# Attention output merged for two heads at once, high and low halves added by VectorE first, and two buffers for the raw K

**Profile.** How to read it: one execution, slowest core, us unless ns; L and a number is a source line. 1 busy time by engine, 2 the same in 40 slices (tenths; PEclk the granted TensorE clock), 3 DMA queues, 4 the chain that set the end, 5 groups by cost and what they waited for, 6 DMA issues and landing times. The chain is left out here.

```text
span 1368.8 us, 25143 instructions
## 1 busy us (share of the span) xinstructions
PE 1309.9 (96%) x9324; PEld 1127.9 (82%) x9324; DVE 888.4 (65%) x1333; ACT 868.1 (63%) x1701; POOL 972.4 (71%) x1141
## 2 busy tenths in 40 slices
PE   5899999999999999999999999999999999799977
PEld 5788888888888888888888888888888888668855
DVE  3566567656765677667765776567657766657655
ACT  3677666666666766776667666666766667456521
POOL 4877887689777976697768876887689676226433
PEclk9999999999999999999999999999999999899878
DMA  4010000000001011010000000000000003000000
GB/s 130 17 39 13 17 1 9 9 17 1 9 1 39 1 39 32 25 47 1 9 9 17 1 9 9 17 1 9 9 1 2 1 2 107 2 0 1 1 0 16
DMA packets 24904, 22.98 MB, mean 17 GB/s; under 512 B 4432, under 2 KB 24528, under 8 KB 24784
## 3 DMA queue, kind: packets, MB, share of 16 engines
q1 hardware_dynamic: 24784, 21.38, 5.1%
HBM read 20.85 MB, written 0.52 MB: 16 GB/s over the span
## 5 line engine op out<-in xcount | busy, mean ns | idle before, releaser
L762 DVE TENSOR_REDUCE negm<-psS 128x1 f32<-128x1024 f32 x256 | 311.6, 1218 | 203.1 <-PE psS L421 203.1
L677 ACT ACTIVATE pT_hi<-psT 128x512 fp32r<-128x512 f32 x512 | 291.8, 602 | 237.1 <-PE psT L431 223.4
L768 DVE TENSOR_TENSOR pT_lo<-psT,pT_hi 128x512 fp32r<-128x512 f32 x512 | 330.0, 684 | 110.5 <-ACT pT_hi L677 110.0
L326 POOL TENSOR_TENSOR kT<-kraw,khi 64x512 fp32r<-64x512 f32 x252 | 324.7, 1288 | 0.0
L640 ACT ACTIVATE prob<-psS,negm 128x1024 f32<-128x1024 f32 x256 | 286.2, 1118 | 1.0 <-DVE negm L762 1.0
L431 PE MATMUL psT<-ident,prob 128*128 128x128 f32 x2048 | 268.4, 274 | 2.1 <-DVE pT_lo L768 2.1
L447 PE MATMUL psO<-pT_hi,v 128*128 128x256 f32 x1024 | 268.0, 294 | 2.1 <-DVE pT_lo L768 1.8
L431 PEld LDWEIGHTS psT<-ident,prob 128*128 128x128 f32 x2048 | 233.2, 140 | 36.1 <-issue 10.4
L448 PE MATMUL psO<-pT_lo,v 128*128 128x256 f32 x1024 | 256.4, 283 | 0.0
L320 POOL CAST khi<-kraw 128x512 fp32r<-128x512 f32 x126 | 77.2, 612 | 193.6 <-ACT kraw L650 190.9
L447 PEld LDWEIGHTS psO<-pT_hi,v 128*128 128x128 f32 x1024 | 195.8, 191 | 3.3 <-DVE pT_lo L768 3.1
(11 more groups left out here) (245 smaller groups left out, 1704.2 us busy)
## 6 DMA issues: line engine op xcount, KB each, us to landing
cst<-in_ctx_dram SPq DMA_DIRECT2D x12, 512.0 KB, 3.9
oT<-in_ctx_dram SPq DMA_DIRECT2D x4, 512.0 KB, 5.1
wraw<-in_L_xattn_Wk_dram SPq DMA_DIRECT2D x8, 256.0 KB, 2.7
wraw<-in_L_xattn_Wv_dram SPq DMA_DIRECT2D x8, 256.0 KB, 2.6
wraw<-in_L_xattn_Wq_dram SPq DMA_DIRECT2D x8, 256.0 KB, 2.7
wo<-in_L_xattn_Wo_dram SPq DMA_DIRECT2D x8, 256.0 KB, 2.7
ff_wdn<-in_L_ffn_w_down_dram SPq DMA_DIRECT2D x1, 704.0 KB, 7.5
ff_win<-in_L_ffn_w_gate_dram SPq DMA_DIRECT2D x1, 640.0 KB, 4.4
```

Source lines behind the costliest of these rows:

```text
L326: pool.tensor_tensor(kT[half, m // 2 % KRING, h, 1, :], raw[own, :], khi[own, :].bitcast(F32), ALU.subtract).then_inc(k_split, 1)
L677: act.activation(pT_hi[:, i % PRING, :], psT[:, t % 2, :], ACT.Copy).then_inc(ph_ok, 1)
L762: dve.tensor_reduce(negm[:, g % 2, h, qt, c:c + 1], psS[:, qt, :], AX.X, ALU.max, negate=True)\
L768: dve.tensor_tensor(pT_lo[:, i % PRING, :], psT[:, t % 2, :], pT_hi[:, i % PRING, :].bitcast(F32), ALU.subtract).then_inc(pl_ok, 1)
```

**Starting point.**

| what | value |
|---|---|
| time, median of three runs | 1366.54 us |
| the profiled execution's span | 1368.8 us |
| TensorE matmul / weight load busy | 1309.9 us (96%) / 1127.9 us (82%) |
| VectorE busy | 888.4 us (65%) |
| ScalarE busy | 868.1 us (63%) |
| GpSimd busy | 972.4 us (71%) |
| mean granted TensorE clock | 0.982 |
| from the first to the last `post` | 186.9 to 1183.2 us |

**Task.**

```python
q = (scale * (Q @ Wq + bq)).reshape(bs, q_len, NH, DM)
k = (K @ Wk + bk).reshape(bs, kv_len, NH, DM)
v = (V @ Wv + bv).reshape(bs, kv_len, NH, DM)
a = jax.nn.softmax(jnp.einsum('nlhd,nshd->nhls', q, k), axis=-1)
o = jnp.einsum('nhls,nshd->nlhd', a, v).reshape(bs, q_len, NH * DM)
x = x + o @ Wo + bo
# then a self attention over 256 positions and a quantized feed-forward layer, not touched
```

**Modification.**

`post`, `weigh_out` and `add_out` handle a pair of heads: four calls per group instead of eight. For that ScalarE now copies only the low output out of `psO`, and VectorE adds it to the high output and writes the sum of head `h` into half `h % 2` of the partitions of `oT`. The raw K gets two buffers, and `k_raw` waits for the split before the last one. Of the eight merges of the last group four are left, two in step 14 and two at the end. Two of the four context pieces staged first go through `prob` and no longer `oT`.

```diff
-        kraw = tile("kraw", [P, PIECE])
+        kraw = tile("kraw", [P, 2, PIECE])
-        oT = tile("oT", [P, GH, ORING, S])
+        oT = tile("oT", [P, GH // 2, ORING, S])
+        olow = tile("olow", [HD, S])
...
             def post(g, k, dst):
-                h, qt = k // QT, k % QT
-                wait(pe, oc_ok, STEPS * g + 12 + h + 1)
+                p, qt = k // QT, k % QT
+                wait(pe, oc_ok, STEPS * g + 12 + 2 * p + 2)
                 for c in range(NCH):
-                    last = pe.transpose(dst[:, c * P:(c + 1) * P], oT[:, h, out_slot(g, c), qt * P:(qt + 1) * P],
+                    last = pe.transpose(dst[:, c * P:(c + 1) * P], oT[:, p, out_slot(g, c), qt * P:(qt + 1) * P],
                                         ident[:, :])
...
-                if k < 8 and g >= 1:
+                if k < 4 and g >= 1:
                     post(g - 1, k, psW[:, :])
-                elif k == 8 and g >= 1:
+                elif k == 4 and g >= 1:
                     turn_o(g - 1)
-                elif k == 9 and g >= 1:
+                elif k == 5 and g >= 1:
                     project_o(g - 1)
...
-                elif k >= 13 and g + 1 == GP:
-                    wait(pe, comb, 16 * g + 2 * (2 * (k - 13) - 1) + 1 if k > 13 else 0)
-                    post(g, 2 * (k - 13), psW[:, :])
+                elif k == 14 and g + 1 == GP:
+                    post(g, 0, psW[:, :])
...
             def k_raw(m, src):
                 wait(act, k_ps, m + 1)
-                if m >= FIRST - 1:
-                    wait(act, k_split, 4 * m if m >= FIRST else 4)
-                dst = raw_of[m] if m < FIRST else kraw[:, :]
+                if m >= FIRST:
+                    wait(act, k_split, 4 * (m - 1))
+                dst = raw_of[m] if m < FIRST else kraw[:, m % 2, :]
...
                 wait(act, av_ok, 4 * n + 4)
-                if c == 1:
-                    wait(act, post_ps, 8 * (g - 1) + 2 * h + 2)
-                act.activation(oT[:, h, out_slot(g, c), :], psO[:, 0:S], ACT.Copy).then_inc(oc_ok, 1)
+                wait(act, oc_ok, n)
+                act.activation(olow[:, :], psO[HD:2 * HD, 0:S], ACT.Copy).then_inc(olow_ok, 1)
...
+            def out_sum(n):
+                g, c, h = place(n)
+                half = slice(HD * (h % 2), HD * (h % 2) + HD)
+                wait(dve, olow_ok, n + 1)
+                if c == 1:
+                    wait(dve, post_ps, 4 * (g - 1) + 2 * (h // 2) + 2)
+                dve.tensor_tensor(oT[half, h // 2, out_slot(g, c), :], psO[0:HD, 0:S], olow[:, :], ALU.add)\
+                   .then_inc(oc_ok, 1)
+
             def weigh_out(g, k, src):
...
-                dve.tensor_tensor(oweighed[:, :, :], src.rearrange("p (c d) -> p c d", c=NCH),
-                                  wts[:, h, qt, :].unsqueeze(2).to_broadcast([P, NCH, 2 * HD]), ALU.mult)\
-                   .then_inc(comb, 1)
+                for a in range(2):
+                    own = slice(HD * a, HD * a + HD)
+                    last = dve.tensor_tensor(oweighed[:, :, own], src.rearrange("p (c d) -> p c d", c=NCH)[:, :, own],
+                                             wts[:, 2 * p + a, qt, :].unsqueeze(2).to_broadcast([P, NCH, HD]), ALU.mult)
+                last.then_inc(comb, 1)
...
-                dve.tensor_reduce(on[:, qt, h * HD:(h + 1) * HD],
-                                  oweighed[:, :, :].rearrange("p c (a d) -> p d (c a)", a=2), AX.X, ALU.add)\
-                   .then_inc(comb, 1)
+                dve.tensor_reduce(on[:, qt, p * P:(p + 1) * P], oweighed[:, :, :].rearrange("p c d -> p d c"), AX.X,
+                                  ALU.add).then_inc(comb, 1)
...
+                out_sum(n)
                 if prep_unit(n) is not None:
                     prep_low(prep_unit(n), psW[:, :])
```

More of the change, by code:

```diff
@@ L136, in cross_attention @@
         xn = prob[:, 0, :].rearrange("p (b d) -> p b d", d=D)[:, 0:B * QT, :]
-        staging = [oT[:, i, 0:KPP, :] for i in range(FIRST)]
+        staging = [oT[:, i, 0:KPP, :] if i < 2 else prob[:, i - 1, :].rearrange("p (k d) -> p k d", k=KPP)
+                   for i in range(FIRST)]
         bank_S = [psS[:, a, i:i + 512] for a in range(QT) for i in (0, 512)]
         bank_T = [psT[:, i, :] for i in range(2)]
-        raw_of = [kraw[:, :], oweighed[:, :, :].rearrange("p a d -> p (a d)"),
-                  on[:, :, :].rearrange("p a d -> p (a d)"), kraw[:, :]]
+        raw_of = [kraw[:, 0, :], kraw[:, 1, :], on[:, :, :].rearrange("p a d -> p (a d)"),
+                  oweighed[:, :, :].rearrange("p a d -> p (a d)")]
         s_x, s_bias = sem("s_x"), sem("s_bias")
@@ L159, in cross_attention @@
         o2_ps, o2_ok, y_ps, y_ok = sem("o2_ps"), sem("o2_ok"), sem("y_ps"), sem("y_ok")
+        olow_ok = sem("olow_ok")
         bo_in, bo_ok, part = sem("bo_in"), sem("bo_ok"), sem("part")
@@ L318, in split_piece @@
                 wait(pool, kraw_ok, m + 1)
-                raw = raw_of[m] if m < FIRST else kraw[:, :]
+                raw = raw_of[m] if m < FIRST else kraw[:, m % 2, :]
                 pool.tensor_copy(khi[:, :], raw).then_inc(khi_ok, 1)
@@ L372, in add_out @@
             def add_out(g, k):
-                h, qt = k // QT, k % QT
+                p, qt = k // QT, k % QT
                 if k == 0:
                     wait(pool, o2_ps, g)
-                wait(pool, comb, 16 * g + 2 * k + 1)
+                wait(pool, comb, 8 * g + 2 * k + 1)
                 pool.tensor_tensor(oweighed[:, 0:2, :], oweighed[:, 0:2, :], oweighed[:, 2:4, :], ALU.add)\
                     .then_inc(part, 1)
[L379 to L383, removed]
+                wait(pool, part, k + 1)
+                pool.tensor_tensor(on[:, qt, p * P:(p + 1) * P], oweighed[:, 0, :], oweighed[:, 1, :], ALU.add)\
+                    .then_inc(comb, 1)
             SD, SH = D // 16, P * 16 // D
@@ L397, in _ @@
                                pattern=[[SD, SH]], channel_multiplier=-1).then_inc(tail.masks, 1)
-            for k in range(6):
+            wait(pool, tail.w_in[0], 16)
+            wait(pool, tail.w_in[1], 16)
+            pool.tensor_tensor(tail.w[:, 0, :, :], tail.w[:, 0, :, :], tail.w[:, 1, :, :], ALU.add).then_inc(tail.kv_ok, 1)
+            for k in range(2):
                 add_out(GP - 1, k)
[L400 to L404, removed]
         @block.tensor
@@ L498, in turn_o @@
             def turn_o(g):
-                wait(pe, comb, 16 * (g + 1))
+                wait(pe, comb, 8 * (g + 1))
                 for half in range(2):
@@ L581, in _ @@
                 if n + LEAD < N:
-                    if k < 8 and g >= 1:
-                        wait(pe, comb, 16 * (g - 1) + 2 * k + 1)
-                    elif k == 8 and g >= 1:
+                    if k < 4 and g >= 1:
+                        wait(pe, comb, 8 * (g - 1) + 2 * k + 1)
+                    elif k == 4 and g >= 1:
                         wait(pe, o2_ok, 2 * g)
-                    elif k == 9 and g >= 1:
+                    elif k == 5 and g >= 1:
                         wait(pe, y_ok, g)
@@ L590, in _ @@
                     project_k(n + LEAD, psW[:, :])
-                if g == GP - 1 and k >= 13:
-                    wait(pe, comb, 16 * g + 2 * 2 * (k - 13) + 1)
-                    post(g, 2 * (k - 13) + 1, psW[:, :])
+                if g == GP - 1 and k == 14:
+                    wait(pe, comb, 8 * g + 1)
+                    post(g, 1, psW[:, :])
                 turn(n, 2)
@@ L611, in _ @@
                     turn_ctx(u, cst, psW[:, :])
-            pe.wait_ge(comb, 16 * (GP - 1) + 2 * 5 + 1)
-            post(GP - 1, 6, psW[:, :])
+            pe.wait_ge(comb, 8 * (GP - 1) + 2 * 1 + 1)
+            post(GP - 1, 2, psW[:, :])
             pe.wait_ge(exp_ok, 2 * N)
-            post(GP - 1, 7, bank_S[0])
+            post(GP - 1, 3, bank_S[0])
             pe.wait_ge(tail.kv_ok, 1)
@@ L713, in _ @@
                 c, h = k // GH, k % GH
-                if k == 8 and g >= 1:
+                if k == 4 and g >= 1:
                     o_out(g - 1)
@@ L800, in weigh_end @@
                 wait(dve, rL_ok, g + 1)
-                wait(dve, comb, 16 * g)
+                wait(dve, comb, 8 * g)
                 dve.tensor_tensor(flat4(wts[:, :, :, :]), flat4(edif[:, :, :, :]), wide(rL), ALU.mult).then_inc(wts_ok, 1)
@@ L828, in weigh_out @@
             def weigh_out(g, k, src):
-                h, qt = k // QT, k % QT
-                wait(dve, post_ps, 8 * g + k + 1)
+                p, qt = k // QT, k % QT
+                wait(dve, post_ps, 4 * g + k + 1)
                 if g == last_group:
-                    wait(dve, wts_ok, GP + h)
+                    wait(dve, wts_ok, GP + 2 * p + 1)
                 elif k == 0:
                     wait(dve, wts_ok, g + 1)
-                wait(dve, comb, 16 * g + 2 * k)
-                dve.tensor_tensor(oweighed[:, :, :], src.rearrange("p (c d) -> p c d", c=NCH),
```

(29 more changed lines are left out.)

**Outcome.** The kernel now needs 1.8% less time.

The changed kernel takes 1342.10 us (median, 1340.72 to 1343.44) against 1366.22 us for the kernel before, run beside it: a ratio of 0.9824, 95% interval 0.9809 to 0.9838, so 24.1 us less.

A forecast was written before the change was run, and what follows sets the result against it. The prediction took TensorE to bound the kernel where the change acts, so time follows what it issues in a step. 1366.5 - 17 (merges) - 6 (second raw K buffer) - 3 (last group) = 1340.5 us, between 1332 and 1351 us.

The forecast's parts named there:

- TensorE bounds the loop, the others have slack: Long loop of 128 steps: TensorE busy 96% of the span, nearly without gaps, so time follows what it issues per step.
- 28 merges at 0.6 us, 17 us: Seven groups each lose four of eight `post` calls, four transposes each; about 0.6 us per call, 17 us saved.
- The second buffer for the raw K, 6 us: ScalarE's wait for GpSimd's split, reaching TensorE nine times for 8.2 us, goes; some waiting stays, so 6 us saved.
- The last group, 3 us: Last three steps and end: VectorE's queue releases TensorE; four 690 ns weighings go, GpSimd's adds shrink, one hop added: 3 us.
- The added hop hidden in the loop: VectorE's 64x256 add each step, 0.35 us, stays hidden because the output bank is wanted again only about 5 us later.
- The way to a loss that the prediction priced at 1372 us: VectorE waits for ScalarE's copy each step, delaying maximum and transposes 0.25 us, 32 us over 128 steps; slower: 0.03.
- The sum, 1340.5 us: Whole kernel: 1366.5 less 17, 6 and 3 us gives 1340.5 us; faster by over 0.2% at 0.94.

**Why the prediction was right, and where it was not.**

**The main cause, shown.** Of the 24.1 us, 16.3 by the medians come from merging two heads at once: with the merges changed and one buffer for the raw K the kernel took 1349.24 us against 1365.52 before, and in its profiled execution the steps that hold the dropped merges were 16.9 us shorter together. They come from TensorE, which issues 28 times four transposes fewer in the loop and which waits 28 times less for the bank `psW` to be read. A whole merge's work put back into 28 steps of the changed kernel lengthened these steps by 18.0 us in all (19.0 by the medians), the four transposes alone by 12.1 (13.3), and VectorE's operations alone by 1.6 (4.4). By step: 8.23 us without a merge, 8.66 with the transposes, 8.84 with the whole merge, 8.26 with VectorE's part. The medians of the three lie 1 to 3 us higher; in the loops of the profiled executions such a surplus, 1.5 to 1.6 us, was in the first step of the first group, where nothing was put back and where a stretch ran at a granted clock of 0.50 or 0.51 instead of 1.00.

**TensorE bounds the loop, the others have slack.** Right in the loop. VectorE's busy time rose by 6 us while the kernel lost 24, and 1.8 us of work more on VectorE cost a step 0.03 us. In the last group the slack was not there, see below.

**28 merges at 0.6 us, 17 us.** Right in mechanism and nearly in size. In the steps 0 to 9 of the last seven groups, which hold them, the changed kernel took 16.3 us less, and 16.9 less with one buffer for the raw K. Each dropped merge gives 0.60 to 0.65 us, 0.8 in the group that also prepares the context, and each of the 28 that stay in the loop up to step 13 costs 0.03 to 0.08 us more: the weighing is now two instructions of 418 ns, 0.75 us and not 0.69 together, and the projection of K waits for it. The prediction put the 0.6 us down to what TensorE issues. It is two things, the transposes (0.43 us) and the wait for the weighing (about 0.16 us).

**The second buffer for the raw K, 6 us.** Right. It is worth 7.1 us by the medians and 6.3 by the loop. ScalarE's wait for GpSimd, which held TensorE nine times for 8.2 us, is gone. Step 12 of seven groups had it, behind the step in which GpSimd splits the next group's weights, and twice the first group. As predicted the gain is not the whole wait, since GpSimd's backlog shows later: 0.5 us in the last step of the first group, where TensorE waits for ScalarE's copy of the raw V, and 0.7 us in the step behind it, where it waits for the split of V.

**The last group, 3 us.** This is the term that missed. The prediction held that VectorE's in-order queue releases TensorE there, so that four weighings fewer would count in full, against one more hop. The runs show 0.8 us, and 0.4 in the profiled executions as they stand. Three things make it up.

The merges that were taken out of the steps 13 and 15 gave 1.4 us: step 13 went from 8.28 to 7.52 us, and from the start of step 14 to ScalarE's last copy 14.73 us pass and not 15.37. It is so little because TensorE then waits longer for VectorE's low part of the probabilities. In step 13, before and after:

```profile
1162.32 1.25 PE L431 MATMUL psT<-ident,prob 128*128 128x128 f32 x8 [0.41 <-DVE pT_lo L768]
```

```profile
1137.14 1.25 PE L430 MATMUL psT<-ident,prob 128*128 128x128 f32 x8 [0.98 <-DVE pT_lo L765]
```

Then 0.6 us are lost. After the last product ScalarE's copy now hands on to VectorE's addition, so that 0.98 us pass from the copy's start to the transposes of the merge and not 0.53. From there to the transposes of the merged output it takes 4.47 us, 4.34 before. The end of the last step before the change, from the timeline:

```profile
1181.88 0.38 ACT L739 ACTIVATE oT<-psO 128x256 f32<-128x256 f32 x1 [1.55 <-PE psO L448]
...
1182.41 0.63 PE L494 MATMUL psW<-ident,oT 128*128 128x128 f32 x4 [0.56 <-ACT oT L739]
...
1186.75 0.66 PE L502 MATMUL psW<-ident,on 128*128 128x128 f32 x4 [1.05 <-DVE on L845]
```

The same after it:

```profile
1155.74 0.38 ACT L736 ACTIVATE olow<-psO 64x256 f32<-64x256 f32 x1 [1.55 <-PE psO L447]
...
1156.15 0.42 DVE L832 TENSOR_TENSOR oT<-psO,olow 64x256 f32<-64x256 f32 x1 [0.57 <-ACT olow L736]
1156.72 0.63 PE L493 MATMUL psW<-ident,oT 128*128 128x128 f32 x4 [1.01 <-DVE oT L832]
...
1161.19 1.11 PE L501 MATMUL psW<-ident,on 128*128 128x128 f32 x4 [1.19 <-DVE on L854]
```

With VectorE's addition left out, and with it the low outputs, step 14 to the transposes of the merged output took 19.58 us and not 20.18, so leaving the hop out gains 0.6 us at the end, 0.45 of it between the copy and the transposes of the merge.

The rest is the clock. The four transposes of the merged output take 1.11 us and not 0.66, because the granted clock in their stretch was 0.50, the lower level of 1.2 GHz; it was 0.70 in the same stretch before the change, where it fell during and behind them. The windows, before and then after:

```profile
1186.70:1188.40 1.70, 0.66 (x4) 0.42 (x5) 0.00 (x0) 0.84 (x2) 0.00 (x0) 0.70 0.00 0
```

```profile
1161.10:1163.30 2.20, 1.11 (x4) 0.71 (x5) 0.04 (x1) 0.84 (x2) 0.00 (x0) 0.50 0.00 0
```

This is not shown to come from the change. In the kernel without the addition the same transposes followed the same idle time of 1.19 us and took 0.70 us. In the changed kernel with only VectorE's part of a merge put back they took 0.66 us, and the projection behind them 1.97 us and not 3.75: there the clock was at 1.00 throughout, and the whole stretch from step 14 to the addition into `y` took 23.89 us, against 26.11 in the changed kernel and 25.71 before.

**The added hop hidden in the loop.** Right, though the addition takes 0.42 us where the prediction estimated 0.35. Without it the loop took 1102.68 us, with it 1102.33. The bank of the outputs is wanted again 4.7 us behind the start of the next step's scores (1097.76 behind 1093.06), near the 5 us of the prediction, and the addition ends 0.94 us behind it. The way to a loss that the prediction priced at 1372 us, a delay of the next maximum in each step, does not occur: the maximum starts 1.00 us behind the scores with the addition (1094.06 behind 1093.06) and did so without it (345.80 behind 344.80). In either kernel that distance is 1.00 or 1.01 us in 101 or 102 of 127 steps and 1.35 in 24 others. The margin is small: the addition ends only 0.06 us earlier.

```profile
1093.06 0.50 PE L420 MATMUL psS<-kT,q_hi 64*128 64x512 f32 x2
1093.16 0.38 ACT L736 ACTIVATE olow<-psO 64x256 f32<-64x256 f32 x1 [0.36 <-PE psO L447]
...
1093.58 0.42 DVE L832 TENSOR_TENSOR oT<-psO,olow 64x256 f32<-64x256 f32 x1 [1.90 <-ACT olow L736]
...
1094.06 1.22 DVE L759 TENSOR_REDUCE negm<-psS 128x1 f32<-128x1024 f32 x1
```

**The sum, 1340.5 us against 1342.10 measured.** It lies so near partly by luck. The last group gave 2.2 us less than its term, and the first group 0.7 us that no term had: in its step 0 TensorE waited 1.02 us for ScalarE's copy of the raw K instead of 1.68 with one buffer for the raw K as well. The new places of the first four pieces' raw K are the likely reason, but no run had them alone.

**What stays open.** The loop alone is 26.0 us shorter, the start up to it 0.5 and the end 0.4 longer: 25.1. The medians differ by 24.1. Of the 26.0 us, 1.5 are the clock and not the change: in steps 14 and 15 of the first group the kernel before ran for a while at a granted clock of 0.50, the kernel with the merges changed and one buffer at 1.00, behind waits of 1.83 and 1.85 us. The start was between 38.1 and 39.3 us in the eight profiled kernels, and the stage behind the loop, which the change does not touch, between 171.5 and 177.0, with the granted clock. What decides when the clock falls was not found, and only one execution of each kernel was profiled, so how much of a median such stretches are is not known.

**What to carry to other kernels.**

Where one engine bounds a loop, price a change by the distance from one step's start to the next on that engine, in a step with the work and in one without; here 0.60 us so read against 0.61 us for a merge put back, and busy times of the other engines said nothing. Such a difference can hold a wait as well as the work: here 0.43 us of transposes and 0.16 us for the bank that they filled. Price the end of the kernel apart from the loop: there the added hop was on the path (0.45 us from ScalarE's last copy to the transposes), and work taken from one engine turned in part into a longer wait for another (0.98 us where it had been 0.41). And before a difference between two traces is put down to an edit, look in which steps it lies and at the granted clock there: a few us at the lower level cost 1.5 us here in steps that no edit had touched, as much as two or three merges.

**What the runs showed of the hardware.**

An fp32 multiply of 128x512 on VectorE with both operands in SBUF took 0.68 to 1.82 us. In 27 of 28 cases it started while GpSimd's subtraction of 128x512 ran, and ended about 0.55 us after it. In the one case where the multiply started first it took 0.68 us, and GpSimd's operation took 1.69 us instead of 1.28. With the large operand in PSUM the multiply took 0.68 us in all 28 cases. With a sum of 1.1 us behind it, such a multiply a step lengthened the step by 0.16 us where it took 0.99 us, and by 0.85 where it took 1.68.

The Trainium skill's page "SBUF — State Buffer", section "Who interferes with whom", says that a VectorE instruction with two SBUF inputs contends with a GpSimd instruction that reads SBUF, that the port pair which both share is an exclusive lock, and that the order of issue decides which of the two is blocked. The trace agrees, with 1.68 us for VectorE's multiply where it came second and 0.68 where it came first. VectorE's new addition has one operand in PSUM and shows no such spread (0.415 to 0.421 us over 128, of which 108 started while a GpSimd operation with two inputs ran).

ScalarE's copy of 256 columns out of PSUM took 0.382 us on 64 partitions and 0.385 on 128.

TensorE's projection of 8 matmuls at the end took 1.97 us at a granted clock of 1.00 and 3.75 us at 0.50.
